# Expert dispatch in a Metaformer block: padding rows that the scatter's bounds check skips, and one padding tile for all experts

### What is the reference?

```python
x = x + conv_ref(_ln_c(x))          # depthwise 3x3, batch norm, ReLU, prune, 1x1 conv, batch norm, ReLU, prune
t = _to_tokens(x)                   # (16, 784, 128)
t = t + ffn_ref(_ln_t(t))           # 16 experts, each token goes to its best 2
x = _from_tokens(t, x)

def ffn_ref(x, wg, w0, w1, wo):     # HIDDEN = 256
    top_vals, top_idx = top_k(x @ wg, 2)
    top_w = softmax(top_vals)
    dense_w = sum(one_hot(top_idx, 16) * top_w[..., None], axis=-2)
    for e in range(16):
        out = out + dense_w[..., e:e+1] * ((silu(x @ w0[e]) * (x @ w1[e])) @ wo[e])
```

### What was edited?

Padding rows get row numbers from 25,088 (`TOP * TOKENS`) on, which lie behind the last row of `result`; `result` shrinks by its 31 x 256 trash rows, and every scatter into it carries a bounds check that skips rows whose number is over 25,087. All padding rows may now share the same numbers, so `padrow` shrinks from 32 rows per partition to 2, its fill and its row numbers with it; the 16 pad transfers and the spare transfer all read these 2 rows. VectorE's step that raised the row numbers between the spare and the pad transfers is gone, with the wait for it. Slots 8 to 11 get buffers of their own.

```diff
-        result = nc.dram_tensor("result", [TOP * TOKENS + (EXPERTS + SPARE) * PAIR, P], F32).ap()
+        result = nc.dram_tensor("result", [TOP * TOKENS, P], F32).ap()
...
-        padrow = sb("padrow", [P, 2 * EXPERTS, ROW])
+        padrow = sb("padrow", [P, 2, ROW])
...
-        xd_last = padrow[:, 0:2 * (SLOTS - EARLY), :].rearrange("p (u h) c -> p u h c", h=2)
-        yb_last = padrow[:, 2 * (SLOTS - EARLY):, :].rearrange("p k c -> p (k c)")[:, 0:(SLOTS - EARLY) * 2 * P].rearrange(
-            "p (u h d) -> p u h d", u=SLOTS - EARLY, h=2)
+        xd_last = sb("xd_last", [P, SLOTS - EARLY, 2, ROW])
...
-        yb_first = sb("yb", [P, EARLY, 2, P])
-        yb = [yb_first[:, u, :, :] if u < EARLY else yb_last[:, u - EARLY, :, :] for u in range(SLOTS)]
+        yb_all = sb("yb", [P, SLOTS, 2, P])
+        yb = [yb_all[:, u, :, :] for u in range(SLOTS)]
...
         def pad(eng, eng_type, first):
-            eng.wait_ge(pad_rows, 1)
...
                 eng.dma_start(sent[bass.ds(at[k], PAIR), :].rearrange("(p h) c -> p h c", h=2),
-                              padrow[:, 2 * (first + k):2 * (first + k) + 2, :]).then_inc(pad_done, 16)
+                              padrow[:, :, :]).then_inc(pad_done, 16)
...
-            sp.dma_start(sent[EXPERTS * REGION:, :].rearrange("(p t) c -> p t c", p=P),
-                         padrow[:, 0:2 * SPARE, :]).then_inc(spare_done, 16)
+            sp.dma_start(sent[EXPERTS * REGION:, :].rearrange("(t p h) c -> p t h c", p=P, h=2),
+                         padrow[:, :, :].unsqueeze(1).to_broadcast([P, SPARE, 2, ROW])).then_inc(spare_done, 16)
...
-            g.iota(padrow[:, :, P + 1:P + 2].bitcast(I32), pattern=[[P, 2 * EXPERTS]], base=TOP * TOKENS,
+            g.iota(padrow[:, :, P + 1:P + 2].bitcast(I32), pattern=[[P, 2]], base=TOP * TOKENS,
                    channel_multiplier=1).then_inc(pool_set, 1)
...
                         g.indirect_dma_start(out=result, out_offset=bass.IndirectOffsetOnAxis(
-                            ap=xd[v][:, h, P + 1:P + 2].bitcast(I32), axis=0), in_=yb[v][:, h, :], in_offset=None
-                        ).then_inc(y_out[v], 16)
+                            ap=xd[v][:, h, P + 1:P + 2].bitcast(I32), axis=0), in_=yb[v][:, h, :], in_offset=None,
+                            bounds_check=TOP * TOKENS - 1, oob_is_err=False).then_inc(y_out[v], 16)
...
-            dve.wait_ge(spare_done, 16)
-            pad_to = padrow[:, :, P + 1:P + 2].bitcast(I32)
-            v.tensor_scalar(pad_to, pad_to, SPARE * PAIR, None, ALU.add).then_inc(pad_rows, 1)
```

More of the change, by code:

```diff
@@ L234, in block_kernel @@
             sem(s) for s in ("choose_step", "place_step", "gate_step", "used_step", "pos_read", "used_done")]
-        sending, choosing, pad_rows, bn_step = sem("sending"), sem("choosing"), sem("pad_rows"), sem("bn_step")
+        sending, choosing, bn_step = sem("sending"), sem("choosing"), sem("bn_step")
         sent_done = sems("sent_done", 2)
```

### What did one profiled run look like?

One profiled execution on the slowest core, in us unless ns is written; L12 is line 12 of the kernel. 1 busy time (PEld: TensorE's weight loads), 2 busy tenths in 40 slices (PEclk: granted clock), 3 DMA queues, 4 the chain that ended last, 5 costly groups with the idle time before them and its releaser, 6 DMA issues.

```text
span 608.2 us, 13344 instructions
## 1 busy us (share of the span) xinstructions
PE 550.9 (91%) x4013; PEld 469.3 (77%) x4014; DVE 459.8 (76%) x1384; ACT 379.3 (62%) x1047; POOL 433.4 (71%) x443
## 2 busy tenths in 40 slices
PE   7899998888898887766799999999999999999992
PEld 6555555555555555556799999999999999999991
DVE  4489999999999999968466666667686767677763
ACT  2256565555555555441577777777777777777760
POOL 4006777777777777777777777777777777777775
PEclk8999999999999998988799999999999999999996
DMA  6799111111111111111953333363655546463767
GB/s 164 211 316 324 50 54 50 48 53 48 53 53 53 48 52 49 54 54 50 225 158 100 107 107 104 100 208 100 186 168 170 186 148 202 135 223 100 245 210 266
DMA packets 50787, 79.56 MB, mean 131 GB/s; under 512 B 13408, under 2 KB 34656, under 8 KB 50624
## 3 DMA queue, kind: packets, MB, share of 16 engines
q1 hardware_dynamic: 36384, 51.24, 28.7%
q0 software_dynamic: 13504, 27.88, 13.6%
q10 hardware_dynamic: 864, 0.00, 0.1%
HBM read 40.69 MB, written 38.41 MB: 130 GB/s over the span
## 4 chain that ended last, share of the span: by engine, by line
PE 58%; DVE 28%; issue 7%; ACT 3%; POOL 1%; DMA 1%; DVEq 1%; POOLq 0%; SPq 0%; ACTq 0%
PE pair L1228 27%; PE pair L1238 16%; DVE acc_x L732 9%; PE pair L1221 4%; PE pair L1116 4%; ACT h L555 3%; DVE mk L749 3%; PE pair L1107 3%; DVE idx L779 2%; DVE mk L739 2%; DVE top L775 1%; DVE xpad L716 1%; PE pair L1208 1%; POOL result L506 1%; DVE acc_x L756 1%
## 5 line engine op out<-in xcount | busy, mean ns | idle before, releaser
L490 POOL DMA_INDIRECT sent<-rows,slot x192 | 193.4, 1007 | 99.2 <-issue 55.1
L506 POOL DMA_INDIRECT result<-yb,acc_x x154 | 154.9, 1006 | 46.9 <-issue 46.3
L1031 DVE TENSOR_TENSOR acc_x<-xpad,pair 128x512 f32<-128x512 f32 x113 | 77.7, 688 | 88.5 <-ACT xpad L655 86.2
L1228 PE MATMUL pair<-xT_hi,wup_hi 128*128 128x256 f32 x452 | 137.6, 304 | 0.0
L1228 PE MATMUL pair<-xT_hi,wup_lo 128*128 128x256 f32 x452 | 128.3, 284 | 0.0
L1228 PE MATMUL pair<-xT_lo,wup_hi 128*128 128x256 f32 x452 | 128.3, 284 | 0.0
L1107 PE MATMUL pair<-xpad,tap_diag 128*128 128x392 f32 x320 | 115.1, 507 | 13.8 <-DVE xpad L716 13.8
L1238 PE MATMUL pair<-wo_sb,acc_x 128*128 x904 | 119.0, 274 | 0.6 <-DVE acc_x L1031 0.6
L1238 PEld LDWEIGHTS pair<-wo_sb,acc_x 128*128 128x128 f32 x904 | 110.3, 191 | 0.8 <-issue 0.8
L1107 PEld LDWEIGHTS pair<-xpad,tap_diag 128*128 128x128 f32 x320 | 59.0, 192 | 60.1 <-DVE xpad L716 22.8
L655 ACT ACTIVATE xpad<-pair 128x512 f32<-128x512 f32 x113 | 67.5, 597 | 56.2 <-PE pair L1228 53.3
(11 more groups left out here) (195 smaller groups left out, 820.8 us busy)
## 6 DMA issues: line engine op xcount, KB each, us to landing
rows<-result SPq DMA_DIRECT2D x14, 768.0 KB
acc_x<-sent SPq DMA_DIRECT2D x77, 130.0 KB, 2.1
xres<-in_x SPq DMA_DIRECT2D x16, 392.0 KB, 3.7
out_x<-h SPq DMA_DIRECT2D x7, 768.0 KB
padrow<-sent SPq DMA_DIRECT2D x36, 130.0 KB, 2.1
w<-in_L_ffn_w SPq DMA_DIRECT2D x2, 2048.0 KB, 12.6
sent<-rows,slot POOLq DMA_INDIRECT x192
result<-yb,acc_x POOLq DMA_INDIRECT x154, 2.5
```

What stands on the lines that cost most here:

```text
L490: g.indirect_dma_start(out=sent, out_offset=bass.IndirectOffsetOnAxis(ap=to[:, t, c:c + 1], axis=0), in_=from_[:, t, c, :], in_offset=None ...
L506: g.indirect_dma_start(out=result, out_offset=bass.IndirectOffsetOnAxis(ap=xd[v][:, h, P + 1:P + 2].bitcast(I32), axis=0), in_=yb[v][:, h, ...
L1031: v.tensor_tensor(hh[:, (u - 1) % 2, :], sg[:, (u - 1) % 2, :], upP[(u - 1) % 2][:, 1, :], ALU.mult).then_inc(h_done, 1)
L1228: ins = t_.matmul(upP[k][:, c // 2, c % 2 * PAIR:(c % 2 + 1) * PAIR], wp[:, k, chunk], xp[:, k, :, :].rearrange("p h n -> p (h n)"), start ...
```

### How fast was the old version?

| | |
|---|---|
| median of three runs | 607.58 us (606.92 to 607.90) |
| the profiled execution's own time | 609.94 us |
| its span in the trace | 608.2 us |
| TensorE busy | 550.9 us, 91% of the span |
| VectorE busy | 459.8 us, 76% |
| GpSimd busy | 433.4 us, 71% |
| ScalarE busy | 379.3 us, 62% |
| scatters into `result` (line 506) | 226, from 305.7 to 603.7 us |
| scatters into `sent` (line 490) | 196, the last ends at 305.4 us |
| mean DMA busy share, 305 to 545 us | 0.42 to 0.58 |

### What was expected?

The prediction took GpSimd's 226 back-to-back scatters in the second stage to decide the end, with no slack. It added 0.4 us for a nearly free check to 607.6 us, giving 608.0 us, range 602.5 to 622.0.

### Faster or slower?

The edit cost 0.97% of the run time.

The changed kernel takes 613.24 us, the median of four runs (610.59 to 613.60), against 607.25 us before on the same chip; the ratio is 1.0097, with a 95% interval of 1.0074 to 1.0120. It is slower by about 6 us. In a later comparison with six runs the ratio was 1.0106 (1.0082 to 1.0129).

The account below looks back on a forecast made before the run.

Parts of the forecast that it names:

- its upper end: Top of the predicted range, 622.0 us: a check costing about 60 ns in each scatter into the result.
- 2.3 us for 10 ns: Second stage, GpSimd: each 10 ns added to a scatter's body costs 226 x 0.01 = 2.3 us.
- GpSimd sets the end and has no slack: Second stage: GpSimd's last scatter starts at 602.68 us, ScalarE's last output is written at 592.77; the chain of waits ends there.
- the eight scatters of backlog: End of the second stage: GpSimd runs some eight scatters behind ScalarE's last output.
- one register load hides: Between scatters on GpSimd: the 0.30 us gap stays as it is, so the check's one register load should hide.
- nearly free, within a few nanoseconds: Inside each GpSimd scatter: likeliest case for the check's cost, adding 0.4 us to the kernel's time.
- scatters are 1.27 us apart: Second stage, GpSimd: 226 scatters back to back, 0.97 us each with 0.30 us between.
- The strongest way to the other side: GpSimd's scatters: skipped rows spare descriptors and shorten the body where pairs are padded, giving 602.5 us; chance of faster 0.25.
- the backlog would shrink by four scatters: GpSimd's backlog of eight scatters at the end shrinks by four, 4 x 1.27 = 5.1 us, with padding rows skipped.
- the smaller fill and VectorE's dropped step lie off the path: Kernel start: GpSimd's 3.56 us fill is off the chain of waits; VectorE's 0.19 us step gives at most a tenth of a microsecond.

### Why was the prediction right in its direction and missed the size?

It forecast slower as the likeliest outcome (0.42), but its single time, 608.0 us, stood for no change that matters, and the measured 613.24 us lies in the range of 602.5 to 622.0. That the range holds it is in part luck: its upper end was set for a check of about 60 ns, the check costs 11 to 15 ns, and by the prediction's own 2.3 us for 10 ns that gives 610 to 611 us. The rest came from a wait that the prediction did not count.

**That GpSimd sets the end and has no slack.** Right for the changed kernel, and not shown for the old one. The prediction read it from the one trace of the old kernel, of an execution of 609.94 us, longer than every timed one (605.20 to 609.92 us). There GpSimd's first scatter started 4.9 us after ScalarE's first output, and its last one 9.9 us after ScalarE's last output, so half of the eight scatters of backlog were there from the start. In the changed kernel it started 1.1 us behind and ended 13.6 us behind. VectorE's subtraction of the weights holds up scatters; with it left out the changed kernel fell from 613.24 to 606.82 us, while the old one stayed (607.41 against 607.40 us): in its trace the last store is issued only 0.8 us before the last scatter ends. The change costs nothing that shows once GpSimd has time to spare. How an execution of the old kernel of usual length ends was not traced.

**That one register load hides, and that each 10 ns in the scatter costs 2.3 us.** Right for GpSimd's own stretch. With the check alone, and no row skipped, the plain scatter took 0.982 us and not 0.971, and the gaps grew by 0.1 us in all. That is 226 x 0.011 + 0.1 = 2.6 us.

**That the check is "nearly free, within a few nanoseconds", 0.4 us.** This is the step that failed, a term that was mis-sized. The body grew by 11 to 12 ns against the old kernel's trace, so the plain part alone is 2.5 to 2.7 us. Without the subtraction it takes 967 ns in the old kernel and 982 ns in the changed one, a difference of 15 ns.

**That scatters are 1.27 us apart.** This left out what the sum needed next. The 226 scatters before took 298.0 us, 1.32 us each, because 25 of them were stretched to 1.1 to 1.6 us. A scatter that starts while VectorE runs an operation with two inputs in SBUF waits for its end. All 25 and, in the changed kernel, all 37 stretched scatters start so, and those that start so and aren't stretched had, but for one, 0.2 us or less of the operation left. The check alone brought 28 and 29 stretched scatters in its two traces, the whole change 35 and 37, and their excess grew from 10.1 to 14 or 15 us. That the meetings make the stretches was shown by the runs without the subtraction, which have 5 and 6. The Trainium skill states this contention in "SBUF — State Buffer", section "Who interferes with whom": a VectorE instruction with two SBUF inputs contends with a GpSimd instruction that reads SBUF. The traces agree for the start of a scatter, with up to 0.65 us of waiting, and not for the rest of it: such an operation that began 0.36 us into a scatter ran in its usual 0.95 us, and neither waited.

Why there are more meetings is argued, not shown. VectorE's operations come round with each pair, every 2.54 us. With the gaps of 0.305 us, two plain scatters took 2 x (0.971 + 0.305) = 2.552 us, so GpSimd nearly kept step with them, and only some scatters met one. With the check they take 2 x (0.983 + 0.305) = 2.576 us: GpSimd drifts against them by 0.036 us a pair and not 0.012.

**The strongest way to the other side: skipped rows spare GpSimd work.** It did not happen. The last scatters of the changed kernel carry skipped rows alone, and the plain ones take 0.98 us like full ones. GpSimd's queue moved 25.93 MB instead of 27.88 in the same 13,504 packets. That the backlog would shrink by four scatters, 5.1 us, stood on no row.

**That the smaller fill and VectorE's dropped step lie off the path.** Supported: the old kernel with the check and the skipped rows, which keeps the fill and the step, took 611.47 us, and the whole change, which drops both, 613.04 us, so dropping them gained nothing that shows. In the first stage VectorE's first operation from `cen` into `xpad` starts at 12.71 us before and 11.33 us after, but two executions of the old kernel with the check alone, whose fill is the large one, have 12.34 and 11.30 us: it varies by execution.

The main cause, then: the bounds check adds 11 to 12 ns to each of 226 scatters on GpSimd, whose last scatter ends the changed kernel, and with it more scatters are held up by VectorE, 25 before, 28 to 30 with the check alone or with check and skip, 35 and 37 with the whole change. GpSimd's second stage took 298.0 us before, in its one trace, 302.5 and 302.7 us with the check alone, 303.1 and 303.6 us with check and skip, and 305.1 and 305.7 us with the whole change. In time, the check alone cost 0.25% (0.06% to 0.45%) in one comparison and 0.82% (0.53% to 1.12%) in another, where check and skip cost 0.84% and the whole change 1.06%. So the check alone gives more than half of the growth of the stage. How much of the rest belongs to the moved buffers or the one padding tile is open: the second stage of the whole change is about 2 us longer than that of check and skip, all in stretched scatters, and no run took the buffers by themselves.

### What carries over to other kernels?

Where an engine issues one instruction after another without a pause and ends the kernel, count in nanoseconds per instruction times their number: here 12 ns x 226 is 2.7 us, and nothing that the change removed made up for it. Check that the engine ends the kernel in an execution of usual length: the one trace before the change was of the longest execution on record, and its backlog was half inherited from the stage before. Divide an engine's whole stretch by its instruction count and compare it with the plain distance; the difference (1.32 against 1.27 us here) is a wait that no idle column shows, and it can change when the period does. Skipping rows in a transfer did not shorten the instruction that issues it, 0.98 us either way.

### What did the runs show of the hardware that was not expected?

A scatter whose 128 rows are all skipped occupies GpSimd as long as one that writes them all, 0.98 us. A bounds check in the scatter costs 11 to 15 ns, with or without rows to skip.

A scatter was held only when it started under a VectorE operation with both inputs in SBUF: at 442.23 us it took 1.48 us, at 444.02 us 1.63 us. In the two kernels' traces that holds for all 62 stretched scatters, and no scatter that started outside such an operation took over 1.00 us. An operation of that kind that began 0.36 us into a scatter, at 441.30 us, ran in its usual 0.95 us, and the scatter in its usual 0.98 us.
